# Second attention's weights and first contexts loaded under the routed experts, two buffers for key parts, batch 0's scores over both pairs of score banks

## The diff under test

The weights, biases and first two contexts of the second attention get buffers that live through the routed experts and are loaded there: the small ones after the zeroing store at that block's start, the two spread weights into the tiles of the normalised rows once these have been scattered. The pack of the spread weights stays at the second attention's start, on ScalarE. The high and low key parts have two buffers, by the parity of the batch. The scores by query of batch 0 alternate between `s_ps` and `st_ps`, and batch 0's first scores by key wait until all eight of its row maxima are taken. VectorE's opening is reordered: its fills of the stacked buffers are spread among its other work, and it normalises batch 0 instead of GpSimd. The transpose of the first four maxima of batch 0 is one step earlier, and the row statistics of the slots are taken one period later.

```diff
...
+        self.wq_spread = spread[:, 0:KD * tiles, :].rearrange("p (k t) d -> p k (t d)", k=KD)
+        self.wk_spread = spread[0:CTX_H, KD * tiles:2 * KD * tiles, :].rearrange("p (k t) d -> p k (t d)", k=2)
...
+    def load(self, sp):
+        ctx_t, wq, wk, wv, wo, q_bias, k_bias, v_bias, out_bias, ident_in = self.sources
+        sp.dma_start(self.wv[:], wv.rearrange("(k p) n -> p k n", p=CTX_H)).then_inc(self.weights_in, 16)
+        sp.dma_start(self.ident[:], ident_in).then_inc(self.weights_in, 16)
+        for k in range(KD):
+            rows = wo.rearrange("(k h s) n -> k h s n", k=KD, s=32)[k, :, 0:L1_HD, :]
+            sp.dma_start(self.wo[:, k, :], rows).then_inc(self.weights_in, 16)
+        for m in range(2):
+            sp.dma_start(self.kb[:, m:m + 1], k_bias.rearrange("(m g r) a -> m r a g", m=2, g=2)[m, 0:L1_HD],
+                         allow_slow_non_contiguous=True).then_inc(self.biases_in, 16)
+            sp.dma_start(self.qb[:, m:m + 1], q_bias.rearrange("(m g r) a -> m r a g", m=2, g=2)[m, 0:L1_HD],
+                         allow_slow_non_contiguous=True).then_inc(self.biases_in, 16)
+        sp.dma_start(self.vb[:], v_bias.rearrange("(k p) -> p k", p=P), allow_slow_non_contiguous=True)\
+          .then_inc(self.biases_in, 16)
+        sp.dma_start(self.obias[:], out_bias.partition_broadcast(P)).then_inc(self.biases_in, 16)
+        for b in range(2):
+            sp.dma_start(self.c[b][:], ctx_t[b].rearrange("(k p) n -> p k n", p=CTX_H)).then_inc(self.c_loaded[b], 16)
+
+    def load_spread(self, sp):
+
+        wq, wk = self.sources[1:3]
+        sp.dma_start(self.wk_spread, wk.rearrange("(k p) n -> p k n", p=CTX_H)).then_inc(self.weights_in, 16)
+        sp.dma_start(self.wq_spread, wq.rearrange("(k p) n -> p k n", p=P)).then_inc(self.weights_in, 16)
+
...
+        act.wait_ge(self.weights_in, self.WEIGHTS)
+        for k in range(KD):
+            for m in range(2):
+                for dst, src in ((self.wk, self.wk_spread), (self.wq, self.wq_spread)):
+                    act.activation(dst[:, k, m, :].rearrange("p (r a g) -> p r a g", a=4, g=2),
+                                   packed_columns(src, k, m), ACT.Copy).then_inc(self.packed, 1)
+
...
+        k_hi = [sb(f"k_hi{i}", [P, 2, SEQ], F32R) for i in range(2)]
+        k_lo = [sb(f"k_lo{i}", [P, 2, SEQ], F32R) for i in range(2)]
...
+        KEY_ONES = (1, 3 + CHUNKS, 5 + CHUNKS)
...
+        def score_banks(u):
+
+            return st_ps if u < PAIRS and u % 2 else s_ps
...
+                if b < 3:
+                    sp.wait_ge(ones_set, KEY_ONES[b])
                 sp.wait_ge(k_hi_done, b + 1)
-                stack(k_st[b % 3], (0, L1_HD), k_hi, k_stacked)
+                stack(k_st[b % 3], (0, L1_HD), k_hi[b % 2], k_stacked[b % 2])
                 sp.wait_ge(*emptied("k", b))
-                stack(k_st[b % 3], (2 * L1_HD,), k_lo, k_stacked)
+                stack(k_st[b % 3], (2 * L1_HD,), k_lo[b % 2], k_stacked[b % 2])
...
-            load_context(0)
-            sp.dma_start(wk_spread[:], wk.rearrange("(k p) n -> p k n", p=CTX_H)).then_inc(weights_in, 16)
-            sp.dma_start(wv_sb[:], wv.rearrange("(k p) n -> p k n", p=CTX_H)).then_inc(weights_in, 16)
...
-            sp.dma_start(wq_spread[:], wq.rearrange("(k p) n -> p k n", p=P)).then_inc(weights_in, 16)
-            sp.dma_start(ident[:], ident_in).then_inc(weights_in, 16)
...
-            load_context(1)
...
-                rows = wo.rearrange("(k h s) n -> k h s n", k=KD, s=32)[k, :, 0:L1_HD, :]
-                sp.dma_start(wo_sb[:, k, :], rows).then_inc(weights_in, 16)
             sp.dma_start(slot_rows[:], slot_in.rearrange("e s d -> (e s) d").rearrange("(t p) d -> p t d", p=P))\
...
-            sp.wait_ge(ones_set, 3)
             for b in range(2):
                 stack_k(b)
                 load_context(b + 2)
...
+                if b >= 1:
+                    for t in range(NT):
+                        ins = pool.tensor_scalar(xn_sb[b % 2][:, t, :], x_sb[b % 2][:, t, :], mean_var[:, t, 0:1],
+                                                 rstd[:, t:t + 1], ALU.subtract, ALU.mult)
+                    ins.then_inc(xn_ready, 1)
                 if b == 0:
                     pool.wait_ge(obias_ready, 1)
...
-                if b >= 1:
-                    act.wait_ge(k_stacked, 96 * b)
+                if b >= 2:
+                    act.wait_ge(k_stacked[b % 2], 96 * (b // 2))
                 for m in range(2):
...
+                if b < 3:
+                    act.wait_ge(ones_set, KEY_ONES[b] + 1)
...
-            act.wait_ge(weights_in, WEIGHTS)
-            for k in range(2):
-                for m in range(2):
-                    act.activation(wk_sb[:, k, m, :].rearrange("p (r a g) -> p r a g", a=4, g=2),
-                                   packed_columns(wk_spread, k, m), ACT.Copy).then_inc(packed, 1)
...
+            constants.pack(act)
             act.wait_ge(biases_in, BIASES)
             for b in range(2):
                 key_hi(b)
...
-                    if i == 5 and is_batch(p + 1):
+                    if i == (5 if is_batch(p) else 4) and is_batch(p + 1):
                         max_hi(p + 1, 0)
...
-                    pe.wait_ge(k_stacked, 96 * (b + 1))
-                if u >= 1:
+                    pe.wait_ge(k_stacked[b % 2], 96 * (b // 2 + 1))
+                if u >= PAIRS:
                     pe.wait_ge(max_done, u)
+                elif u >= 2:
+                    pe.wait_ge(max_done, u - 1)
                 for t in range(NT):
                     for g in range(2):
                         rows = slice(HEAD_ROWS * g, HEAD_ROWS * g + STACK)
-                        ins = pe.matmul(s_ps[:, g, t, :], q_st[b % 3][rows, i, t * P:(t + 1) * P],
+                        ins = pe.matmul(score_banks(u)[:, g, t, :], q_st[b % 3][rows, i, t * P:(t + 1) * P],
                                         k_st[b % 3][rows, i, :], start=True, stop=True)
                 ins.then_inc(s_done, 1)
 
...
                 if u >= 1:
                     pe.wait_ge(exp_done, u)
+                else:
+                    pe.wait_ge(max_done, PAIRS)
...
             pe.wait_ge(weights_in, WEIGHTS)
-            pe.wait_ge(ones_set, 6 + CHUNKS)
-            pe.wait_ge(packed, 8)
-            keys(0)
-            values(0)
             pe.wait_ge(vb_set, 1)
             for k in range(KD):
                 ins = pe.matmul(o_ps[0][:, 0:D], vb_wide[:, k, :], wo_sb[:, k, :], start=(k == 0), stop=(k == KD - 1))
             ins.then_inc(vb_turned, 1)
-            keys(1)
-            values(1)
+            pe.wait_ge(constants.packed, constants.PACKED)
+            for b in range(2):
+                keys(b)
+                values(b)
+            pe.wait_ge(ones_set, 6 + CHUNKS)
             pe.wait_ge(obias_ready, 1)
             for p in PERIODS:
                 for i in range(PAIRS):
...
-                    if i == 5 and is_batch(p + 1):
+                    if i == (5 if is_batch(p) else 4) and is_batch(p + 1):
                         turn_max(p + 1, 0)
...
-                dve.tensor_reduce(dst[:, :, i % CHUNK_PAIRS, :], s_ps[:], AX.X, ALU.max, negate=True)\
+                dve.tensor_reduce(dst[:, :, i % CHUNK_PAIRS, :], score_banks(u)[:], AX.X, ALU.max, negate=True)\
...
-            for i in range(3):
+            def fill(i):
                 dve.memset(k_st[i][:].bitcast(F32), 1.0).then_inc(ones_set, 1)
-            for i in range(3):
                 dve.memset(v_sb[i][:], 1.0).then_inc(ones_set, 1)
+
+            dve.wait_ge(biases_in, BIASES)
+            dve.tensor_copy(vb_wide[:], vb_sb[:].unsqueeze(2).to_broadcast([P, KD, P])).then_inc(vb_set, 1)
+            fill(0)
             for c in range(CHUNKS):
                 dve.memset(nm[c][:], 0.0).then_inc(ones_set, 1)
             combine(0)
             statistics(0)
-            dve.wait_ge(ones_set, 6 + CHUNKS)
-            dve.wait_ge(biases_in, BIASES)
-            dve.tensor_copy(vb_wide[:], vb_sb[:].unsqueeze(2).to_broadcast([P, KD, P])).then_inc(vb_set, 1)
-            key_lo(0)
+            fill(1)
+            dve.wait_ge(newton_step, NEWTON_STEPS)
+            for t in range(NT):
+                ins = dve.tensor_scalar(xn_sb[0][:, t, :], x_sb[0][:, t, :], mean_var[:, t, 0:1], rstd[:, t:t + 1],
+                                        ALU.subtract, ALU.mult)
+            ins.then_inc(xn_ready, 1)
             dve.wait_ge(vb_turned, 1)
             dve.tensor_tensor(obias[:], obias[:], o_ps[0][:, 0:D], ALU.add).then_inc(obias_ready, 1)
+            key_lo(0)
+            fill(2)
             key_lo(1)
             for p in PERIODS:
...
-                    if i == 5 and is_batch(p + 1):
+                    if i == (5 if is_batch(p) else 4) and is_batch(p + 1):
                         max_lo(p + 1, 0)
...
-                    if i == 7 and p == -1:
+                    if i == 7 and p == 0:
                         dve.wait_ge(slots_loaded, 64)
...
```

(93 more changed lines are left out.)

## The program it belongs to

```python
x = x + L0_xattn(layernorm(x), ctx_768, ...)      # 8 heads of 64
x = x + L0_ffn(layernorm(x), ...)                 # 8 experts, the 2 best of each row
x = x + L1_xattn(layernorm(x), ctx_768, ...)      # 16 heads of 16, below
x = x + L1_ffn(layernorm(x), ...)                 # 16 experts with 64 slots each

def L1_xattn(x, cond):
    q = (x @ q_w + q_b).reshape(B, N, 16, 16).transpose(0, 2, 1, 3)
    kv = (cond @ kv_w + kv_b).reshape(B, condN, 2, 16, 16)
    k, v = kv[:, :, 0].transpose(0, 2, 1, 3), kv[:, :, 1].transpose(0, 2, 1, 3)
    attn = softmax(einsum('bhnd,bhmd->bhnm', q * 16 ** -0.5, k))
    out = einsum('bhnm,bhmd->bhnd', attn, v).transpose(0, 2, 1, 3).reshape(B, N, 256)
    return out @ proj_w + proj_b
```

## Where the time went without the edit

| what | value |
|---|---|
| time, median of 3 | 1712.3 us |
| profiled execution, its own time | 1710.66 us |
| its span | 1709.0 us |
| TensorE matmul busy | 1405.6 us (82%) |
| VectorE busy | 810.5 us (47%) |
| ScalarE busy | 578.9 us (34%) |
| GpSimd busy | 565.2 us (33%) |
| TensorE busy, 700 to 800 us | 100.0 of 100 us, granted clock 1.00 |
| TensorE busy, 800 to 850 us | 24.6 of 50 us, granted clock 0.69 |
| TensorE busy, 850 to 900 us | 28.2 of 50 us, granted clock 0.60 |
| TensorE busy, 900 to 950 us | 46.7 of 50 us, granted clock 0.97 |

### Its profile

How to read it: one execution, slowest core, us unless ns; L and a number is a source line. 1 busy time by engine, 2 the same in 40 slices (tenths; PEclk the granted TensorE clock), 3 DMA queues, 4 the chain that set the end, 5 groups by cost and what they waited for, 6 DMA issues and landing times. The chain is left out here.

```text
span 1709.0 us, 24802 instructions
## 1 busy us (share of the span) xinstructions
PE 1405.6 (82%) x7660; PEld 1079.4 (63%) x7661; DVE 810.5 (47%) x1632; ACT 578.9 (34%) x1244; POOL 565.2 (33%) x746
## 2 busy tenths in 40 slices
PE   6999999150899999999359999267778699999988
PEld 4666666150788888888235565155556577778777
DVE  3555665461233333332465664365654366666621
ACT  2333333010222223222124555134345455555400
POOL 3111210337055555400444352333441434334300
PEclk9999999555899999999559999678889899999999
DMA  2000100614133332100736642311210123223235
GB/s 80 18 18 17 34 7 7 238 68 160 34 102 101 101 101 99 54 25 25 169 63 107 93 74 40 124 32 31 63 46 31 62 88 112 80 84 115 74 105 160
DMA packets 93746, 129.92 MB, mean 76 GB/s; under 512 B 9202, under 2 KB 72114, under 8 KB 91634
## 3 DMA queue, kind: packets, MB, share of 16 engines
q1 hardware_dynamic: 85842, 95.49, 20.8%
q0 software_dynamic: 7552, 33.56, 6.0%
q10 hardware_dynamic: 288, 0.07, 0.0%
HBM read 87.15 MB, written 29.10 MB: 68 GB/s over the span
## 5 line engine op out<-in xcount | busy, mean ns | idle before, releaser
L1930 DVE TENSOR_TENSOR l0f_prod<-l0f_silu,l0f_u 128x512 f32<-128x512 f32 x78 | 53.7, 688 | 258.0 <-ACT l0f_silu L1649 254.7
L2511 POOL TENSOR_TENSOR l1fe_w_lo<-l1f_stage,l1fe_w_hi 128x768 fp32r<-128x768 f32 x64 | 119.0, 1862 | 171.5 <-ACT l1fe_w_hi L2531 171.5
L1649 ACT ACTIVATE l0f_silu<-l0f_g 128x512 f32<-128x512 f32 x78 | 46.7, 599 | 229.6 <-PE l0f_u L1674 229.6
L2646 DVE TENSOR_TENSOR l1fe_h_lo<-l1fe_prod,l1fe_h_hi 128x512 fp32r<-128x512 f32 x64 | 89.2, 1394 | 50.4 <-ACT l1fe_h_hi L2549 50.4
L60 POOL TENSOR_TENSOR l_nwt<-l_rstd 128x2 f32<-128x2 f32 x48 | 9.3, 194 | 284.3 <-DVE l_rstd L92 281.8
L434 ACT ACTIVATE l_prob<-l_score,l_nmax 128x256 f32<-128x256 f32 x128 | 59.4, 469 | 124.0 <-DVE l_nmax L629 73.6
L1288 DVE TENSOR_REDUCE l_nm<-l_s 128x4 f32<-128x1024 f32 x64 | 78.0, 1219 | 40.9 <-PE l_s L1170 40.9
L1582 POOL TENSOR_TENSOR l0f_w_lo<-l0f_stage,l0f_w_hi 128x2048 fp32r<-128x2048 f32 x21 | 96.4, 4592 | 1.7
L1672 PE MATMUL l0f_yp<-l0f_w_hi,l0f_ht_hi 128*128 x312 | 94.3, 302 | 0.2 <-ACT l0f_y L1643 0.2
L2566 PE MATMUL l1fe_y<-l1fe_w_hi,l1fe_h_hi 128*128 128x256 f32 x256 | 77.1, 301 | 17.2 <-DVE l1fe_h_lo L2646 15.9
L1674 PE MATMUL l0f_yp<-l0f_w_lo,l0f_ht_hi 128*128 x312 | 88.0, 282 | 0.0
(11 more groups left out here) (311 smaller groups left out, 3972.7 us busy)
## 6 DMA issues: line engine op xcount, KB each, us to landing
l0f_stage<-in_L_ffn_w_gate_up POOLq DMA_DIRECT2D x16, 1024.0 KB, 5.1
l0f_stage<-in_L_ffn_w_down POOLq DMA_DIRECT2D x8, 1024.0 KB, 6.3
l1f_stage<-in_L_ffn_Wg SPq DMA_DIRECT2D x16, 512.0 KB, 4.8
l1f_stage<-in_L_ffn_Wu SPq DMA_DIRECT2D x16, 512.0 KB, 5.8
l1f_stage<-in_L_ffn_Wd SPq DMA_DIRECT2D x16, 512.0 KB, 6.8
l1f_comb<-l1fd_combt SPq DMA_DIRECT2D x8, 1024.0 KB, 4.9
l0f_sorted_x<-l0f_zeros SPq DMA_DIRECT2D x1, 4992.0 KB, 19.2
l0f_rows<-l0f_sorted_x SPq DMA_DIRECT2D x39, 128.0 KB, 2.1
```

What stands on the lines that cost most here:

```text
L2511: pool.tensor_tensor(w_lo[s][:, part], stage[s][:, part], w_hi[s][:, part].bitcast(F32), ALU.subtract).then_inc(w_lo_done, 1)
L2646: dve.tensor_tensor(h_lo[i][:], prod[i][:], h_hi[i][:].bitcast(F32), ALU.subtract)\
```

## Forecast, written ahead of the run

The prediction took the second attention's opening, where TensorE waits for weights and then a chain of small steps, as the place of gain: 9 to 10 us there plus 4 us from score banks, 13.5 of 1712.3, giving 1699 us, range 1690 to 1709.

## Timing with the edit

Change in run time: -0.57%.

The changed kernel takes 1701.7 us (median of six runs, 1701.01 to 1705.41) where the kernel before took 1711.59 us (six runs, 1709.51 to 1716.89). The ratio is 0.9943, 95% interval 0.9925 to 0.9960: 9.9 us, 0.57%. Run again on another chip, it took 1699.78 us against 1711.55 us, ratio 0.9929 (0.9906 to 0.9951).

What follows compares the result with a forecast made beforehand.

Steps and rivals of the forecast that it cites:

- The total, 1699 us, and its range: Whole kernel: 13.5 us off 1712.3 us, so 1699 us, range 1690 to 1709, chance 0.76 of over 0.5% faster.
- the 20 us would not come back whole: Second attention's opening: of TensorE's 20.28 us wait before the first keys, only 9 to 10 us are gained.
- The second keys and their two parts: Second attention's opening: keys 1, their high part (0.84 us) and low part follow batch 0's low keys, some 5 us with handovers.
- the 15 us were left as they were: From the transpose of batch 0's rows to the first scores: 15 us, taken as unchanged.
- what goes is mainly the wait of 6.00 us of the second high keys for the stacked transfer of the first: Second attention's opening: this 6.00 us wait disappears and is the main part of the 9 to 10 us gained.
- That the low keys of batch 0 come late, and bound the opening: Second attention's opening: VectorE takes batch 0's low keys only after normalising it (about 1 us); the side bank of keys 1 depends on them.
- The score banks: First scores to first scores by key: two pairs of banks cut 21.2 us to 17 us, 4 us less.
- The slot statistics: Second attention: row statistics of the slots, moved a period later, cost about what they cost before.
- The way to slower: Routed experts: early loads hold up their first tiles by 20 us, outweighing the 13.5, giving 1719 us; slower had chance 0.05.

## Afterwards

### Why the prediction was right in size and wrong in its main cause

**What made the kernel faster is, for the larger part, the early loading of the second attention's weights.** The whole change brought batch 0's first scores by key forward by 14.5 us, counted from the routed experts' last copy (71.8 to 57.3 us). With the loads moved alone, and nothing else of the change, they came 7.9 us sooner; with only the loads put back, 6.3 us sooner. At the end of the second attention, its next block's first load, 12.6 us were left of the whole change (272.0 to 259.4 us), 9.2 us of the loads alone and 6.8 us of the rest. That the loads are the larger part is a reading of single traces: the times, 0.9958 (0.9942 to 0.9974) of the time before with the loads alone and 0.9961 (0.9948 to 0.9975) without them, are alike. TensorE's first keys start 5.2 us after the copy in the changed kernel instead of 20.2 us; with the loads alone it was 12.7 us, and with only the loads put back 20.1 us.

**The total, 1699 us, and its range were right.** 13.5 us were forecast; the second attention gave 12.6 us in the traces, and the kernel 9.9 us on one chip and 11.8 us on another. What lies between the 12.6 and the 9.9 us was not traced in the timed runs themselves. In the profiles it lies in blocks whose instructions the change leaves alone: in eight profiles the first attention ended between 303.4 and 311.2 us, and the part behind the second attention took 624.7 to 631.5 us. The earliest of those ends is that of the kernel before, traced once, so a share of the change in the first attention's end is not ruled out.

**That the 20 us would not come back whole was right, and the size too.** The transpose of batch 0's rows was to come 9 to 10 us earlier; it came 9.0 and 10.1 us earlier in two profiles. That was not luck: the forecast was added up along the rows of batch 0, their normalisation, the low keys of batch 0 and then the second keys with their high and low parts, and this is the chain that the changed kernel shows. The second keys and their two parts were put at some 5 us and took 5.6 us (831.14 to 835.83 + 0.88 = 836.71 us). From the transpose to the first scores the 15 us were left as they were: 14.3 and 15.2 us, against 15.1.

**The step that failed is "what goes is mainly the wait of 6.00 us of the second high keys for the stacked transfer of the first".** With a single key buffer in the changed kernel the transpose came 26.0 us after the copy, against 26.5 and 25.4 us with two. The 6.00 us are the time that ScalarE stood idle, and were more than the path lost even before. There the matmuls of the second keys ended at 838.71 us, and the high keys began at 842.75 us, 4.0 us behind them:

```profile
836.82 1.89 PE L1097 MATMUL l_side<-l_c,l_wk 96*128 96x256 f32 x8
```

And the wait was read from the order before and carried into another order. In the new one VectorE takes the low keys of batch 0 only after normalising its rows; the second keys then wait 8.9 us for the side bank, their matmuls take 3.78 us, and with one buffer the stacked transfer ended only 0.4 us behind them. In other orders the wait does stand on its own. With the early loads and VectorE's old order the second high keys stood 5.2 us behind their matmuls with one buffer; with the late loads and VectorE's new order they followed at once with two. What the second buffer alone is worth in those orders was not run.

**That the low keys of batch 0 come late, and bound the opening, was right.** Put ahead of the sum of batch 0's rows, into time in which VectorE idled for the gather, they brought the transpose forward by another 6.7 us, and the kernel to 0.9896 (0.9858 to 0.9933) of the time before.

**The score banks were right in the trace.** From the first scores to the first scores by key 17 us were forecast instead of 21.2; it took 16.6 and 17.0 us, and 20.7 us with the one pair of banks and the later transpose of the maxima put back. That kernel's time did not tell the 4 us apart from the scatter. The slot statistics cost nothing more, as forecast: from the first scores by key to the store of batch 0, a stretch that holds them in both kernels, it was 52.3 us before and 52.4 after.

**Not foreseen was a part given back at the end of the second attention.** The last projection, eight matmuls with nothing behind them, took 3.75 us instead of 1.97 us, which is 1.8 of the 1.9 us between the 14.5 us gained at the opening and the 12.6 us left. The granted clock had fallen before it, where the kernel before still had full clock at the same work (1.00 against 0.50). It took 3.38 to 3.75 us in all four profiles with both the early loads and two pairs of score banks (the changed kernel twice, with one key buffer, with the low keys first) and 1.97 us in all four that lack one or both. That is one profile of each kernel but one, and the cause stays open.

**The way to slower did not happen.** The early loads were to hold up the routed experts' first tiles. That block, from the end of the first attention to its last copy, took 505.7 us before and 505.7 us after, and TensorE's longest wait in it, for the sorted rows, was 56.1 us before and 55.9 us after.

### What to carry to other kernels

A block that opens by waiting for its weights can have them loaded under the block before; here that alone was worth 9.2 of the 20 us of waiting, because other chains, through VectorE's fills, the rows and the key bank, stood right behind it. Before putting down a gain to one wait that goes, ask in the new order what else ends at the same time: the second buffer took away a wait that ran beside matmuls which were late anyway. Look next at which engine takes results out of a shared bank, and in what order; one take moved into idle time brought the end of the block forward by 6.3 us, about as much as the whole change without the early loads (6.8 us).

### What the runs showed of the hardware

The granted clock of TensorE makes blocks that were not touched move by microseconds. The first attention's instructions are the same in all kernels here. In the kernel before, stretches from its start (window us, busy us and count of TensorE first, the granted clock third from the end):

```profile
35.00:40.00 5.00, 5.00 (x20) 2.63 (x19) 3.28 (x10) 1.99 (x9) 3.37 (x3) 0.81 0.00 0
40.00:45.00 5.00, 5.00 (x25) 3.41 (x25) 3.21 (x9) 2.19 (x8) 0.00 (x0) 1.00 0.02 3
```

and in the kernel with the late loads:

```profile
35.00:40.00 5.00, 5.00 (x14) 2.69 (x13) 2.20 (x6) 1.02 (x4) 3.23 (x3) 0.50 0.00 0
40.00:45.00 5.00, 5.00 (x15) 2.69 (x14) 2.03 (x7) 1.28 (x5) 0.00 (x0) 0.50 0.00 0
45.00:50.00 5.00, 5.00 (x14) 2.76 (x12) 1.46 (x5) 1.89 (x6) 0.00 (x0) 0.50 0.02 3
50.00:60.00 10.00, 10.00 (x39) 7.07 (x39) 4.35 (x12) 3.05 (x11) 0.00 (x0) 0.82 0.00 1
```

At 0.50, which is 1.2 of 2.4 GHz, 14 matmuls fit into a stretch that takes 25 at full clock; TensorE was busy throughout in both. The clock rose some 15 us later in the second, and its first attention ended at 311.2 us, not 303.4; 15 us at half rate lose some 7.5 us, by an estimate from these rows, which is nearly all of it. The same kernel varies too: from 40 to 45 us the changed kernel was granted 0.77 in one profile and 0.65 in the other, and the first attention ended at 305.7 and 306.7 us. The Trainium skill says in "TensorE: Matmul & The Clock Gate", Part 1, that the point at which the clock rises varies from run to run, by about 500 ns to either side. The trace agrees that it varies; the 15 us between the two kernels here are far more than that.

The clock also fell before the second attention's last projection in the kernel after, and not in the kernel before. In the kernel after:

```profile
1058.00:1061.00 3.00, 2.08 (x19) 0.85 (x16) 0.05 (x1) 1.42 (x2) 0.00 (x0) 1.00 0.26 87
1061.00:1064.00 3.00, 1.32 (x9) 0.91 (x7) 0.68 (x2) 0.60 (x1) 0.00 (x0) 0.81 0.00 0
1064.00:1068.00 4.00, 3.40 (x8) 2.14 (x7) 0.56 (x1) 0.00 (x0) 0.00 (x0) 0.50 0.00 0
```

and in the kernel before, the same work 12 us later:

```profile
1073.00:1076.00 3.00, 1.32 (x9) 0.90 (x9) 0.68 (x2) 0.60 (x1) 0.00 (x0) 1.00 0.00 0
1076.00:1080.00 4.00, 1.73 (x8) 1.17 (x7) 0.69 (x1) 0.00 (x0) 0.00 (x0) 1.00 0.15 52
```

In the 3 us before its last projection TensorE had done the same matmuls in both, 1.32 us busy, and was granted 1.00 in the one and fell to 0.50 in the other. What decides that is open; a gain at the opening can so lose 1.8 us, a tenth of a per cent, at the other end of the block.
